# A window-attention kernel with another order of TensorE's stages, one loop over all units, zeros in the warming products, and the projection and residual in two halves

### Which function is being tuned?

```python
def _gn(v, G=32, eps=1e-5):
    g = v.reshape(B_, G, C_ // G, H_, W_)
    m, s = jnp.mean(g, axis=(2, 3, 4), keepdims=True), jnp.var(g, axis=(2, 3, 4), keepdims=True)
    return ((g - m) / jnp.sqrt(s + eps)).reshape(v.shape)

qkv = jnp.einsum('bcxy,oc->boxy', xw, w_qkv)            # xw: windows of _gn(x)
scores = jnp.einsum('bnhd,bmhd->bnmh', q, k) * scale
attn = jax.nn.softmax(scores, axis=-1)                  # the last axis is h: over the 4 heads
out = jnp.einsum('bnmh,bmhd->bnhd', attn, v)
out = jnp.einsum('bchw,oc->bohw', out, w_proj)
x = x + out
```

### What was edited?

TensorE takes its stages in another order: both octets' k and q, with the second half of the projection of unit t-5 between them, then the attended values of t-4, the scores of t, both octets' v of t-2, the first half of the projection of t-4. The projection and the residual are two groups of instructions of one octet each, with semaphores of their own. The loop covers all 64 steps; in its first steps the stages that have no unit yet run on buffers that GpSimd has set to zero at the start of the kernel (14 memsets), and semaphores are given their counts ahead. The warming products take the zeroed queries, and there are 8, 2 and 2 of them for 24, 6 and 4. The lists of ScalarE, VectorE and GpSimd follow the new order. VectorE starts counting after all memsets; the products of the statistics write to the scores' banks, and the channel means are handed over ahead of the variances.

```diff
-    WARM_COUNT, WARM_MEAN, WARM_COEF = 24, 6, 4
+    WARM_COUNT, WARM_MEAN, WARM_COEF = 8, 2, 2
     LATE_STEPS = 4
-    DEV, SPREAD, GROUP_STEPS = 3, 4, 6
+    BETWEEN, VAR, DEV, GROUP_STEPS = 2, 3, 4, 6
     COEF_STEPS = 2
+    PADS = 14
+    LEAD = 0
+    LEAD_V, LEAD_A, LEAD_P = LEAD + 2, LEAD + 4, LEAD + 5
...
-        s_even = sem("even_bank_copied")
-        s_odd = sem("odd_bank_copied")
+        s_k_copied = [sem(f"octet{o}_k_copied") for o in range(2)]
+        s_q_copied = [sem(f"octet{o}_q_copied") for o in range(2)]
+        s_v_copied = [sem(f"octet{o}_v_copied") for o in range(2)]
...
-                sp.wait_ge(s_o_ps, (s + 1) * UPS + 1)
+                sp.wait_ge(s_o_ps, LEAD_A + (s + 1) * UPS + 1)
...
-            pool.memset(xn[:, :, :, N:], 0.0).then_inc(s_pad, 1)
-            pool.memset(keys[:, :, UTOK:], 0.0).then_inc(s_pad, 1)
+            pool.memset(xn[:, :, :, :], 0.0).then_inc(s_pad, 1)
+            pool.memset(plain(xn_high[:, :, :]), 0.0).then_inc(s_pad, 1)
+            pool.memset(plain(xn_low[:, :, :]), 0.0).then_inc(s_pad, 1)
+            pool.memset(keys[:, :, :], 0.0).then_inc(s_pad, 1)
+            pool.memset(queries[:, :, :], 0.0).then_inc(s_pad, 1)
+            pool.memset(values[:, :, :, :], 0.0).then_inc(s_pad, 1)
+            pool.memset(att[:, :, :, :], 0.0).then_inc(s_pad, 1)
+            pool.memset(att_out[:, :, :, :, :], 0.0).then_inc(s_pad, 1)
+            pool.memset(plain(w_high[:, :, :]), 0.0).then_inc(s_pad, 1)
+            pool.memset(plain(w_low[:, :, :]), 0.0).then_inc(s_pad, 1)
+            pool.memset(mv[:, :], 0.0).then_inc(s_pad, 1)
+            pool.memset(spread[:, :], 0.0).then_inc(s_pad, 1)
+            pool.memset(coef[:, :], 0.0).then_inc(s_pad, 1)
             pool.memset(minus_half[:, :], -0.5).then_inc(s_pad, 1)
-            pool.wait_ge(s_pad, 3)
+            pool.wait_ge(s_pad, PADS)
...
-            steps([(normalise_attention, -2), (next_low_part, 3), (sum_halves, 0), (sum_heads, 0)])
+            steps([(sum_halves, -2), (sum_heads, -2), (next_low_part, 1), (normalise_attention, -3)])
...
             def copy_first_v(u):
-                copy_v(u, 0, ps_odd, s_odd)
+                copy_v(u, 0, ps_even, s_v_copied[0])
             def copy_second_v(u):
-                copy_v(u, 1, ps_even, s_even)
+                copy_v(u, 1, ps_odd, s_v_copied[1])
...
-            steps([(copy_attended, -4), (copy_second_k, 0), (copy_second_v, -3), (copy_first_k, 1),
-                   (next_high_part, 2), (copy_first_q, 1), (exp, -1), (copy_second_q, 1),
-                   (copy_first_v, -2), (normalise, -1)])
+            steps([(copy_first_k, 0), (copy_first_q, 0), (copy_second_q, 0), (copy_second_k, 0),
+                   (normalise, -2), (next_high_part, 2), (copy_attended, -4), (exp, -1),
+                   (copy_first_v, -2), (copy_second_v, -2)])
...
-                    pe.matmul(ps_odd[:, 0:TOK], xn_high[:, 0, 0:C], xn_high[:, 0, 0:TOK],
+                    pe.matmul(ps_odd[:, 0:TOK], queries[:, 0, 0:C], queries[:, 0, 0:TOK],
...
-            pe.wait_ge(s_xh, 1)
-            pe.wait_ge(s_bn, STRIPS - 4)
-            keep_warm(WARM_COUNT)
-            pe.wait_ge(s_bn, STRIPS)
-            keep_warm(WARM_MEAN)
...
+            def normalisation():
+                pe.wait_ge(s_warm, 1).then_inc(s_warm, -1)
+                keep_warm(WARM_COUNT)
+                pe.wait_ge(s_warm, 1).then_inc(s_warm, -1)
+                keep_warm(WARM_MEAN)
...
             def first_k(u):
                 pe.wait_ge(s_low, 1).then_inc(s_low, -1)
-                if u > 0:
-                    pe.wait_ge(s_even, 1).then_inc(s_even, -1)
+                pe.wait_ge(s_v_copied[0], 1).then_inc(s_v_copied[0], -1)
                 three_passes(ps_even, 1, u, 0).then_inc(s_k_ps, 1)
             def first_q(u):
-                if u > 0:
-                    pe.wait_ge(s_odd, 1).then_inc(s_odd, -1)
+                pe.wait_ge(s_v_copied[1], 1).then_inc(s_v_copied[1], -1)
                 three_passes(ps_odd, 0, u, 0).then_inc(s_q_ps, 1)
             def second_q(u):
-                pe.wait_ge(s_even, 1).then_inc(s_even, -1)
+                pe.wait_ge(s_k_copied[0], 1).then_inc(s_k_copied[0], -1)
                 three_passes(ps_even, 0, u, 1).then_inc(s_q_ps, 1)
             def second_k(u):
-                pe.wait_ge(s_odd, 1).then_inc(s_odd, -1)
+                pe.wait_ge(s_q_copied[0], 1).then_inc(s_q_copied[0], -1)
                 three_passes(ps_odd, 1, u, 1).then_inc(s_k_ps, 1)
...
             def first_v(u):
                 pe.wait_ge(s_xn, 1).then_inc(s_xn, -1)
-                if u != NUNIT - 3:
-                    pe.wait_ge(s_odd, 1).then_inc(s_odd, -1)
-                project_v(u, 0, ps_odd).then_inc(s_v_ps, 1)
+                project_v(u, 0, ps_even).then_inc(s_v_ps, 1)
             def second_v(u):
-                if u < NUNIT - 3:
-                    pe.wait_ge(s_even, 1).then_inc(s_even, -1)
-                project_v(u, 1, ps_even).then_inc(s_v_ps, 1)
+                project_v(u, 1, ps_odd).then_inc(s_v_ps, 1)
+            def values_copied():
+                for o in range(2):
+                    pe.wait_ge(s_v_copied[o], 1).then_inc(s_v_copied[o], -1)
             def scores(u):
-                if u == NUNIT - 1:
-                    pe.wait_ge(s_odd, 1).then_inc(s_odd, -1)
-                if u > 0:
-                    pe.wait_ge(s_free, 1).then_inc(s_free, -1)
+                pe.wait_ge(s_q_copied[1], 1).then_inc(s_q_copied[1], -1)
+                pe.wait_ge(s_k_copied[1], 1).then_inc(s_k_copied[1], -1)
+                pe.wait_ge(s_free, 1).then_inc(s_free, -1)
...
-                if u >= NUNIT - 4:
-                    pe.wait_ge(s_even, 1).then_inc(s_even, -1)
-                if u == NUNIT - 1:
-                    pe.wait_ge(s_odd, 1).then_inc(s_odd, -1)
                 pe.wait_ge(s_att, 1).then_inc(s_att, -1)
-                if u > 0:
-                    pe.wait_ge(s_res, 1).then_inc(s_res, -1)
+                pe.wait_ge(s_res, 2).then_inc(s_res, -2)
...
-            def project(u):
+            def project(u, o):
+                tokens = att_out[:, u % RING, :, :, :].rearrange("p a j n -> p (a j n)")
+                pe.matmul(ps_o[:, o, 0:TOK], w_proj[:, :], tokens[:, o * TOK:(o + 1) * TOK],
+                          start=True, stop=True).then_inc(s_p[o], 1)
+            def project_first(u):
                 pe.wait_ge(s_o, 1).then_inc(s_o, -1)
-                tokens = att_out[:, u % RING, :, :, :].rearrange("p a j n -> p (a j n)")
-                for o in range(2):
-                    mm = pe.matmul(ps_o[:, o, 0:TOK], w_proj[:, :],
-                                   tokens[:, o * TOK:(o + 1) * TOK], start=True, stop=True)
-                mm.then_inc(s_p, 1)
+                project(u, 0)
+            def project_second(u):
+                project(u, 1)
             def step(t):
-                for stage, offset in ((attend, -4), (second_v, -3), (second_k, 0), (project, -4),
-                                      (first_k, 1), (first_q, 1), (scores, 0), (second_q, 1),
-                                      (first_v, -2)):
-                    if 0 <= t + offset < NUNIT:
-                        stage(t + offset)
-            FULL = 5
-            TURNS = (NUNIT - 1 - FULL) // 2
-            for t in range(-1, FULL):
-                step(t)
-            with pe.Fori(0, TURNS):
-                step(FULL)
-                step(FULL + 1)
-            for t in range(FULL + 2 * TURNS, NUNIT + 4):
-                step(t)
+                first_k(t)
+                first_q(t)
+                project_second(t - 5)
+                second_q(t)
+                second_k(t)
+                attend(t - 4)
+                scores(t)
+                first_v(t - 2)
+                second_v(t - 2)
+                project_first(t - 4)
+            pe.wait_ge(s_w, 48)
+            pe.wait_ge(s_pad, PADS)
+            def given(semaphore, count):
+                pe.wait_ge(s_pad, PADS).then_inc(semaphore, count)
+            given(s_xn, LEAD_V)
+            given(s_v_copied[0], LEAD_V + 1)
+            given(s_v_copied[1], LEAD_V + 1)
+            given(s_free, 1)
+            given(s_att, LEAD_A)
+            given(s_res, 2 * (LEAD_A + 1))
+            given(s_o, LEAD_A)
+            normalisation()
+            with pe.Fori(0, NUNIT // 2):
+                step(0)
+                step(1)
+            project_second(NUNIT - 5)
+            attend(NUNIT - 4)
+            values_copied()
+            first_v(NUNIT - 2)
+            second_v(NUNIT - 2)
+            project_first(NUNIT - 4)
+            project_second(NUNIT - 4)
+            attend(NUNIT - 3)
+            values_copied()
+            first_v(NUNIT - 1)
+            second_v(NUNIT - 1)
+            project_first(NUNIT - 3)
+            project_second(NUNIT - 3)
+            attend(NUNIT - 2)
+            project_first(NUNIT - 2)
```

(104 more changed lines are left out.)

15 lines of the change are left out of this document (8 added, 7 removed).

### What does the profiler show before the change?

How to read it: one execution, slowest core, us unless ns; L and a number is a source line. 1 busy time by engine, 2 the same in 40 slices (tenths; PEclk the granted TensorE clock), 3 DMA queues, 4 the chain that set the end, 5 groups by cost and what they waited for, 6 DMA issues and landing times. The chain is left out here.

```text
span 674.0 us, 40140 instructions; the slowest of 8 cores (668.8 to 674.0 us)
## 1 busy us (share of the span) xinstructions
PE 572.5 (85%) x18474; PEld 483.8 (72%) x18474; DVE 511.5 (76%) x398; ACT 449.5 (67%) x642; POOL 530.0 (79%) x265
## 2 busy tenths in 40 slices
PE   0000286889999999999999999999999999999995
PEld 0000275778888888888888888888888888888873
DVE  3888947467778777777777777788888877778773
ACT  0000036567888888888888888888888888888771
POOL 0001017597999999999999999999999999999893
PEclk9999978799999999999999999999999999999998
DMA  8999800010222222222222222211111111111112
GB/s 244 337 335 334 296 1 2 3 52 2 96 96 95 95 96 95 95 95 96 96 95 96 95 95 95 96 48 48 50 48 48 48 48 48 48 48 48 48 52 97
DMA packets 12565, 65.01 MB, mean 96 GB/s; under 512 B 1392, under 2 KB 2288, under 8 KB 12528
## 3 DMA queue, kind: packets, MB, share of 16 engines
q1 hardware_dynamic: 12528, 64.56, 27.4%
HBM read 38.86 MB, written 25.69 MB: 96 GB/s over the span
## 5 line engine op out<-in xcount | busy, mean ns | idle before, releaser
L266 POOL TENSOR_TENSOR att<-expd,rden 128x1568 f32<-128x1568 f32 x64 | 226.7, 3542 | 1.0 <-DVE rden L589 1.0
L234 POOL TENSOR_TENSOR xn_low<-pixels,xn_high 128x784 fp32r<-128x784 f32 x64 | 119.4, 1866 | 87.7 <-ACT xn_high L286 87.7
L589 DVE RECIPROCAL rden<-den 128x392 f32<-128x392 f32 x64 | 166.0, 2593 | 0.3
L594 DVE TENSOR_TENSOR pixels<-ps_out,pixels 128x784 f32<-128x784 f32 x64 | 62.4, 975 | 118.5 <-PE ps_out L487 118.5
L573 DVE TENSOR_REDUCE smax<-ps_scores 128x392 f32<-128x1568 f32 x64 | 110.9, 1733 | 14.6 <-PE ps_scores L458 14.6
L252 POOL TENSOR_TENSOR half<-expd 128x784 f32<-128x784 f32 x64 | 119.3, 1864 | 3.1 <-ACT expd L352 2.3
L580 DVE TENSOR_TENSOR expd<-smax,ps_scores 128x1568 f32<-128x1568 f32 x64 | 114.4, 1787 | 2.2
L458 PEld LDWEIGHTS ps_scores<-queries,keys 32*64 32x64 f32 x8192 | 91.1, 130 | 21.9 <-issue 21.9
L458 PE MATMUL ps_scores<-queries,keys 32*64 32x49 f32 x8192 | 99.3, 228 | 5.0 <-issue 3.8
L352 ACT ACTIVATE expd<-expd 128x1568 f32<-128x1568 f32 x64 | 96.5, 1508 | 0.6 <-DVE expd L580 0.6
L487 PE MATMUL ps_out<-att_out,w_proj 128*128 128x392 f32 x256 | 96.0, 498 | 1.0 <-PEq L484 1.0
(11 more groups left out here) (52 smaller groups left out, 837.2 us busy)
## 6 DMA issues: line engine op xcount, KB each, us to landing
pixels<-x SPq DMA_DIRECT2D x47, 784.0 KB, 18.6
out<-pixels SPq DMA_DIRECT2D x31, 784.0 KB, 4.1
pixels<-x SPq DMA_DIRECT2D x4, 196.0 KB, 21.7
out<-pixels SPq DMA_DIRECT2D x2, 392.0 KB, 2.7
w_qkv<-w_qkv_t SPq DMA_DIRECT2D x1, 192.0 KB, 8.2
w_proj<-w_proj_t SPq DMA_DIRECT2D x1, 64.0 KB, 8.4
group<-group_mean SPq DMA_DIRECT2D x1, 64.0 KB, 8.6
```

The source lines that it names most:

```text
L234: pool.tensor_tensor(xn_low[:, u % RING, :], unit_pixels(u), plain(xn_high[:, u % RING, :]), ALU.subtract).then_inc(s_low, 1)
L266: pool.tensor_tensor(att[:, u % RING, :, :], expd[:, u % EXPS, :, :], rden[:, u % 2, :].unsqueeze(1).broadcast_to([P, NH, PN]), ALU.mult). ...
L589: dve.reciprocal(rden[:, u % 2, :], den[:, u % 2, :]).then_inc(s_r, 1)
```

### What were the times without the change?

| what | before |
|---|---|
| time, median of 3 (lowest to highest) | 676.51 us (676.31 to 676.68) |
| profiled execution: its own time; span of its slowest core | 675.85 us; 674.0 us |
| TensorE products busy | 572.5 us, 85% |
| GpSimd busy | 530.0 us, 79% |
| VectorE busy | 511.5 us, 76% |
| ScalarE busy | 449.5 us, 67% |
| 200 to 400 us of the span: TensorE, GpSimd, ScalarE, VectorE busy | 200.0, 192.1, 162.3, 161.1 us |
| granted TensorE clock, mean of the core; 100 to 140 us; 200 to 600 us | 0.98; 0.87; 1.00 |
| TensorE's first k product; last unit's second k product | 91.6 us; 642.2 us |

### Did it help?

Change in run time: -0.45%.

| what | before | after |
|---|---|---|
| time, median of 20 runs each, taken together | 675.77 us | 673.54 us |
| ratio after to before, 95% interval | | 0.9955 (0.9937 to 0.9973) |
| span of the profiled execution's slowest core | 674.0 us | 672.0 us |
| TensorE, one step of the loop | 8.60 us | 8.42 us |
| first k product of unit 0 | 91.6 us | 92.9 us |

The change makes the kernel faster by 0.45%, about 3 us, where 11 us were forecast. In some executions of either kernel, and throughout in the first three kernels of the experiments, cores of one half of the chip show a lower granted clock and take longer; the ratio leaves such executions out (the medians do not), and for those three kernels, and the fourth beside them, the median span of the other half, cores 0 to 3, is compared.

What follows compares the result with a forecast made beforehand. TensorE was taken to bound the loop, with GpSimd just behind. The terms, 676.5 - 10.5 (steady steps) - 1 (first five steps) + 1 (clock), gave 666 us; the prediction was 665.5 us, range 657 to 674.

Steps and rivals of the forecast that it cites:

- the first five steps: Loop start: now full steps on zeros, but before no shorter because straight code stalled up to 1.98 us; 1 us gain.
- the step: TensorE's steady loop: two turns between product kinds fall away, one small is added; 0.15 to 0.2 us off, about 8.43 us.
- TensorE bounds the kernel, with GpSimd just behind: In the loop: TensorE's 8.60 us step has no wait of length; GpSimd alone would need about 8.36 us.
- The gain of the steady steps, 58 x 0.18 = 10.5 us: Over the 58 steps both kernels run full: 0.18 us saved in each, 10.5 us, all on the path.
- The small terms: Outside the steady steps: clock start up to 1 us loss, VectorE's later counting caught up, tail unchanged within 1 us.
- The clock: At the start: the clock's slow start with fewer warming products may take 1 us back.
- VectorE's counting: At the start: memsets delay the first counting by about 15 us, but loads bound that stage and it catches up.
- The end: The tail: stays a chain of single units, unchanged within 1 us.
- The risk that was named: Each step: waits for ScalarE's v copies or the residual add 0.4 us; 13 us longer, about 689 us; slower 0.11.

Runs made afterwards that it cites:

- first three kernels of the experiments: The changed kernel again (670.1 us), with first steps as straight code without zeros (677.9 us), and with one loop turn run ahead (660.7 us); cores 0 to 3.
- the fourth beside them: The changed kernel with the first octet's v product put between attended values and scores; cores 0 to 3 took 696.6 us.

### Why was the prediction wrong?

**The outcome and its main cause.** The change is worth 3 us of 676 us (ratio 0.9955, interval 0.9937 to 0.9973), against 11 us forecast (676.5 to 665.5 us). A shorter step, and a first turn of the loop that no longer lies in it, took 15.0 us off the stretch from unit 5 to unit 63, and the first five steps became 12.9 us longer (40.4 us to 53.2 us). The cause of that loss is that these five steps are full ones, on zeros where no unit is there yet (42.1 us at the steady 8.42 us, for 40.4 us before), and that they are also the first pass through the loop's code, which cost 11.1 us more: TensorE stopped three times inside stages of small products, 5.5 us in all, and the clock fell to 1.2 GHz behind the stops. When the same loop was run for one turn on zeros during the loading, when TensorE is idle, the same 1439 products took 41.9 us instead of 51.2 us on the same core of the same chip, and the kernel 660.7 us instead of 670.1 us (cores 0 to 3).

**The step that failed: the first five steps.** The prediction saw stalls in the old straight code, took the old first steps to be as long as full ones for that reason, and gave the new ones a gain of 1 us; they became 12.9 us longer. It left out two things that the trace before could have told. The old steps were short wherever stages were missing: the first k products of units 0 to 3 lay 4.3, 4.7 and 5.5 us apart. And new code is new code in a loop too: the old trace had a stop of 1.9 us and then half clock in the first turn of its loop, and the steps around that turn cost 4.5 us more than steady ones. After the change that cost moved from the later stretch into the first steps, and became 11.1 us (53.2 us for five steps of 8.42 us). With the first steps as straight code without the zeros, the five steps took 43.2 us for 51.2 us on the same core, 8.0 us less, but the three steps behind them, in which the loop's code was then met for the first time, took 16.0 us more than in the changed kernel, and the kernel was 7.8 us slower. So it was not the zeros alone: the time saved there came back, and more, as stops further on.

**Right in size by luck, wrong in its reason: the step.** The forecast was 8.43 us, measured were 8.42 us. The reason given was that the weight loads' idle 0.54 us behind the projection and 0.26 us ahead of the scores are the price of turns between kinds of products, and that two turns fall away where scores stand behind attended values and both v stages together. This is not so. With a v product put between attended values and scores the four stages took 4.88 us for 4.86 us; that step grew only because the residual came later and the attended values waited 0.43 us for it. Attended values with the scores behind them even take 2.98 us in the new order, for 2.78 us as two separate stages in the old one. What the new order does is to keep TensorE from waiting for ScalarE, and most of the idle 0.54 us was that wait. In the old one the first k started 0.14 us behind the end of ScalarE's copy of v (403.11 and 403.25 us), and when half of the projection was taken out of that place, it started no earlier (0.15 us behind the copy, a wait of 0.60 us). Projection and first pass of k took 1.67 us there, and 1.50 us in the new order with the projection whole, where nothing is waited for at this place: 0.17 us of the 0.19 us. That the rest comes out near nothing is read from starts, and no run sets it apart: k and q in fewer groups save about 0.20 us by pieces of 0.1 us (from the second pass of a group to what follows it), which is what the pair of small stages takes back. With the projection whole in the new order the second q waited 0.47 us for the copy of k, and the kernel took 705.9 us: without the split the new order loses.

**"TensorE bounds the kernel, with GpSimd just behind".** Half right. The page has TensorE busy for 200.0 of 200 us in the steady loop, but the modelled duration of a product reaches over the wait that follows, and so a wait of 0.17 us per step was not to be seen as one. The row that hinted at it was the idle 0.54 us of the weight loads ahead of the first k. That TensorE sets the new step of 8.42 us is shown by the kernel whose loop ran once ahead: in its first steps, with GpSimd busy for 23.6 of 41.9 us, TensorE took the same 8.42 us.

**The gain of the steady steps, 58 x 0.18 = 10.5 us.** The term held for these steps (58 x (8.605 - 8.42) = 10.7 us). The whole stretch gave 15.0 us, as the 4.5 us around the old loop's first turn were in it.

**The small terms.** The clock was given 1 us of loss. With fewer but float32 warming products, the first k ran at once at 2.4 GHz (a pass every 0.18 us), where before it ran at 1.2 GHz (0.33 us); yet it started 1.3 us later. VectorE's counting began at 14.4 us for 7.7 us: 6.7 us later, where about 15 us were expected, and it ended 0.4 us later. That is 0.4 us of the 1.3 us; another 0.4 us is VectorE's wait for the product with the channel means, and the other 0.5 us was not traced. The end, from the first k of the last unit on, was 1.1 us shorter, where no change beyond 1 us was expected.

**The risk that was named.** ScalarE's copy of v holding the next k and q up, or the residual holding the attended values up, did not occur in the new order. Both waits are near, however. The next first k starts 0.25 us behind the end of the copy of v that it needs (415.41 and 415.66 us), where a start that waits lies 0.15 us behind; and with a v product put ahead of the scores, which moved them by 0.9 us, the residual held the attended values up by 0.5 us in each step, and cores 0 to 3 took 26.5 us more.

### What carries over to other kernels?

A loop that took the place of straight code here moved the cost of the first pass through the code, and did not remove it; if the engine has idle time ahead, run the loop's body once there on harmless data, and look in the trace for stops inside a stage and for the clock behind them. In a steady loop with two or more busy engines, look for starts that lie a constant 0.1 to 0.2 us behind another engine's copy, also where the page shows the engine as busy: here such a wait, and not the number of turns between kinds of products, was what the order of stages was worth. Work put ahead of a product that waits for a copy was free up to the length of the wait: half of the projection, 0.66 us, stands where the second q would otherwise wait for 0.47 us, and the same half taken from ahead of such a wait and put elsewhere cost 0.66 us in each step.

### What did the runs show of the hardware?

- The first pass of TensorE through code of many small products stopped for 0.5 to 2.7 us at a time, and for 4.95 and 5.58 us while the DMA engines were 97 and 99% busy with loads; the second pass through the same instructions did not stop at all. The Trainium skill, in "Runtime: NRT & Kernel Launch", section "Instruction fetch mechanics", says that instructions are fetched ahead in order by DMA, and that this cost is mostly hidden. The traces differ for TensorE, if the stops are late instructions, as their absence in the second pass suggests: straight code with stages of 128 small products stopped it for 2.4 us. The same section says that a taken branch forces a fetch where its target is not among the code held at the time; behind its first turn the loop's back edge showed no such stop in any of these kernels.
- Stops of about 2 us were followed by 5 us at a mean granted clock of 0.66, and by 10.1 us at 0.50 with another stop of 1.6 us in it; with the stops gone the same stretch ran at 1.00.
- A v product between two stages of small products of other tile sizes added no more than 0.02 us to the four stages, though the weight loads show 0.24 us of idle where scores follow attended values directly.
